# Six gate and up weight slots in place of four, and a smaller scratch for POOL's DMAs

### Which function is being tuned?

```python
xn = _layernorm(x, axis=-1)                # x: 16 x 2048 x 1024
s = _L0_attn_ref(xn, ...)                  # mix, r, w, k, v, g, chunked state, group norm, o_w
# _L0_ffn_ref:
wg = _dequant(w_gate, x.dtype)             # int32 weights, 3072 x 1024
wu = _dequant(w_up, x.dtype)
wd = _dequant(w_down, x.dtype)
gate = jnp.einsum('bsd,hd->bsh', x, wg)
up = jnp.einsum('bsd,hd->bsh', x, wu)
h = jax.nn.silu(gate) * up
ffn = jnp.einsum('bsh,dh->bsd', h, wd)
# the layer:
x = x + s * _silu(ffn)
```

### What does the change do?

The number of slots goes from 4 to 6. Which tiles cast a block and which load the kept copy stays as it was (the `4` in `LAST_CAST_GU` replaces the old value of `NGU`). The scratch that POOL's DMAs use for their descriptors is set to 8192 bytes for each partition, where the default is 16384; two more slots take 8192 bytes for each partition. From the second tile on, POOL issues the first six casts of the next tile at the end of a tile, where it issued four.

```diff
-NGU = 4
+NGU = 6
-LAST_CAST_GU = [3 if h < NGU else 2 + (h + h // 4) % 4 for h in range(NHC)]
+LAST_CAST_GU = [3 if h < 4 else 2 + (h + h // 4) % 4 for h in range(NHC)]
@@ build_program
-    nc = bass.Bass("TRN2", target_bir_lowering=False)
+    nc = bass.Bass("TRN2", target_bir_lowering=False,
+                   dynamic_dma_scratch_size=8192)
@@ pool_program
         for it in range(N_MT):
             nxt = it + 1 < N_MT
             if it:
-                for hc in range(4, 8):
+                for hc in range(4 if it == 1 else NGU, 8):
                     cast_gu(it, hc)
@@
             if nxt:
                 ln_rstd(it + 1, 0)
                 if it:
-                    for hc in range(4):
+                    for hc in range(NGU):
                         cast_gu(it + 1, hc)
```

### What does the profiler show before the change?

The page is one execution under the profiler, slowest core; times in us unless marked ns, Lnnn a source line. Parts: engine busy times, 40 slices in busy tenths (PEclk is TensorE's granted clock), DMA queues, the critical chain, the costliest instruction groups (busy, mean ns, idle before and its releaser), DMA issues.

```text
span 1710.7 us, 26681 instructions; the slowest of 8 cores (1694.2 to 1710.7 us)
## 1 busy us (share of the span) xinstructions
PE 1672.0 (98%) x9318; PEld 782.7 (46%) x9318; DVE 1087.4 (64%) x1847; ACT 484.4 (28%) x811; POOL 194.0 (11%) x405
## 2 busy tenths in 40 slices
PE   7999899999998999999999999999999999999998
PEld 4444444445443454444544445444554445444454
DVE  5565665757755577564775658648576484764756
ACT  2153111432114321152211532115311243211411
POOL 3112301112011120110100011000110001100000
PEclk9999899999999999999999999999999999999999
DMA  9999899996599767997446983557535464354412
GB/s 178 176 167 193 182 233 177 185 179 218 124 180 210 185 218 186 213 214 242 149 116 161 231 280 124 169 164 221 186 123 179 143 218 151 124 184 168 152 68 106
DMA packets 78833, 302.61 MB, mean 177 GB/s; under 512 B 10671, under 2 KB 15088, under 8 KB 73328
## 3 DMA queue, kind: packets, MB, share of 16 engines
q0 software_dynamic: 26912, 94.19, 34.1%
q10 hardware_dynamic: 25776, 124.85, 20.9%
q1 hardware_dynamic: 26016, 81.87, 13.5%
HBM read 346.82 MB, written 44.04 MB: 228 GB/s over the span
## 4 chain that ended last, share of the span: by engine, by line
PE 86%; DMA 9%; DVE 3%; DVEq 1%; issue 1%; POOL 0%; SPq 0%; ACT 0%; POOLq 0%; ACTq 0%
PE PB L1263 19%; PE PB L1268 18%; PE PB L1388 8%; PE PB L1377 8%; PE PB L1567 6%; PE PB L1544 6%; PE PB L1420 5%; DMA sb_gu<-w_gu 3%; PE PB L1489 3%; PE PB L1505 3%; DMA sb_wd<-kept_wd 2%; PE PB L1296 1%; DMA out<-sb_xin 1%; DMA sb_wd<-w_fd 1%; PE PB L1475 1%
## 5 line engine op out<-in xcount | busy, mean ns | idle before, releaser
L1263 PE MATMUL PB<-sb_xnT,sb_gu 128*128 128x512 bf16 x1536 | 366.8, 382 | 10.3 <-DMA sb_gu<-w_gu 8.2
L1268 PE MATMUL PB<-sb_xnT,sb_gu 128*128 128x512 bf16 x1536 | 363.5, 380 | 0.0
L938 DVE SCALAR_TENSOR_TENSOR sb_xin<-PB,sb_xb,sb_dT 128x512 bf16<-128x512 f32 x320 | 218.1, 744 | 167.8 <-PE PB L1296 161.2
L691 ACT ACTIVATE sb_scr<-PB 128x512 bf16<-128x512 f32 x192 | 113.8, 597 | 518.6 <-PE PB L1268 498.8
L1268 PEld LDWEIGHTS PB<-sb_xnT,sb_gu 128*128 128x128 bf16 x1536 | 150.6, 98 | 182.3 <-issue 1.9
L1263 PEld LDWEIGHTS PB<-sb_xnT,sb_gu 128*128 128x128 bf16 x1536 | 140.2, 98 | 198.4 <-issue 52.2
L870 DVE SCALAR_TENSOR_TENSOR sb_hall<-PB,sb_scr 128x512 bf16<-128x512 f32 x192 | 130.6, 684 | 115.0 <-ACT sb_scr L691 115.0
L1388 PE MATMUL PB<-sb_wd,sb_hall 128*128 128x512 bf16 x768 | 179.2, 382 | 7.6 <-DMA sb_wd<-w_fd 5.0
L1377 PE MATMUL PB<-sb_wd,sb_hall 128*128 128x512 bf16 x768 | 176.9, 380 | 1.0 <-DMA sb_wd<-kept_wd 0.9
L700 ACT ACTIVATE sb_wc<-PB 128x512 bf16<-128x512 f32 x64 | 38.2, 597 | 320.5 <-PE PB L1388 320.5
L461 POOL DMA_DIRECT2D sb_gu<-w_gu x106 | 57.6, 544 | 616.0 <-PE PB L1268 563.2
(11 more groups left out here) (162 smaller groups left out, 1699.6 us busy)
## 6 DMA issues: line engine op xcount, KB each, us to landing
sb_gu<-w_gu POOLq DMA_DIRECT2D x106, 512.0 KB, 10.9
sb_gu<-kept_gu ACTq DMA_DIRECT2D x86, 512.0 KB, 4.8
sb_wd<-kept_wd ACTq DMA_DIRECT2D x56, 768.0 KB, 7.0
sb_ring<-kept_ring ACTq DMA_DIRECT2D x34, 1024.0 KB, 6.8
sb_xin<-x SPq DMA_DIRECT2D x48, 512.0 KB, 7.3
kept_gu<-sb_gu SPq DMA_DIRECT2D x24, 512.0 KB, 8.8
sb_ring<-w_g POOLq DMA_DIRECT2D x20, 512.0 KB, 16.7
sb_ring<-w_v POOLq DMA_DIRECT2D x16, 512.0 KB, 12.5
```

Source lines behind the costliest of these rows:

```text
L691: e.activation(out=sb_scr[:, p, :], in_=GB[p][:], func=AF.Silu, bias=0.0, scale=INV127).then_inc(a_silu, 1)
L938: e.scalar_tensor_tensor(out=sb_xin[:, p, c, :], in0=PM[j][:], scalar=sb_xb[:, n, c:c + 1], in1=sb_dT[:, c, :], op0=ALU.add, op1=ALU.mult) ...
L1263: e.matmul(GB[p][:], sb_gu[:, sl, 0, c, :], sb_xnT[:, c, :], start=(c == 0), stop=(c == NC - 1))
L1268: i = e.matmul(UB[p][:], sb_gu[:, sl, 1, c, :], sb_xnT[:, c, :], start=(c == 0), stop=(c == NC - 1))
```

### How long did it take before?

| | before |
|---|---|
| time, median of 3 runs (lowest to highest) | 1714.02 us (1713.42 to 1718.28) |
| span of the profiled execution, slowest core | 1710.7 us |
| spans of the cores | 1694.2 to 1710.7 us |
| TensorE (PE) busy | 1672.0 us, 98% |
| VectorE (DVE) busy | 1087.4 us, 64% |
| ScalarE (ACT) busy | 484.4 us, 28% |
| GpSimd (POOL) busy | 194.0 us, 11% |
| POOL's casting DMA queue | 94.19 MB, 34.1% of the 16 engines' span |
| mean granted TensorE clock, core 0 | 0.991 |
| DMA busy share, first 230 us | 0.99 |
| casts `sb_gu<-w_gu` | 106 of 512 KB |
| loads `sb_gu<-kept_gu` | 86 of 512 KB |

### Did it help?

The edit hardly moved the run time (-0.4%).

The changed kernel takes 1708.59 us (median of 5 runs) against 1715.61 us for the kernel before (median of 5 runs). The ratio is 0.996, with a 95% interval of 0.9946 to 0.9974. It is faster by 0.4%. Some executions run in a slower state of the chip, in which half of the cores show a lower clock: the medians hold all executions, the ratios and intervals leave those out.

The account below looks back on a forecast made before the run. The prediction took the kernel as bound by TensorE, busy for 1672.0 of 1710.7 us, with only its idle time to win. It summed 1714 - 8 + 1.5 to about 1707.5 us, between 1699 and 1719.

Parts of the forecast that it names:

- the 6 to 8 us that TensorE waited for casts: Gate matmuls waiting for casts from w_gu, third and fourth tiles: 8.2 us on core 0, nearly all to be taken away.
- two blocks' time more: Six slots let a cast start two gate and up pairs earlier, at least 7.2 us, covering the longest wait of 4.3 us.
- The copies that keep finished weights: In the third and fourth tiles POOL also waits for these copies before refilling a slot, 48.5 us over seven waits.
- matmuls that run slower behind a wait: Matmuls right after a wait took 2.93 and 2.37 us against 1.83 and 1.74 usual; about 1 us more may return.
- What goes against the gain: Group norm chain, two early transfers and down-weight waits, entered in the sum as 1.5 us added.
- the group norm: The group norm chain may come later behind POOL's casts; no size of its own.
- the waits on the down weights: Waits of 5.0 and 2.6 us on the down weights may grow by one or two.
- two transfers that move early: Two more transfers of 512 KB move early at a tile's end; no size of its own.
- The way to the slower side that was named: Halved scratch lets fewer casts be under way; first two tiles' casts arrive late, about 1728 us; chance of slower 0.15.

### Why was the prediction right, and where its sum was off?

The forecast was 1707.5 us, with a chance of 0.53 for faster; measured were 1708.59 us against 1715.61 us, a ratio of 0.996 (0.9946 to 0.9974).

- **The main cause: casts may be issued two blocks earlier, so TensorE does not wait for them.** The forecast took away nearly all of the 6 to 8 us that TensorE waited for casts, because a cast would get two blocks' time more, at least 7.2 us. The mean wait of a core fell from 6.2 to 0.8 us. For the block with the longest wait, the time between the cast's issue and its matmuls grew from 16.3 to 25.8 us, by 9.5 us. With six slots kept, but each cast made to wait for the matmuls of the block four before it, the kernel took 1725.32 us, a ratio of 1.0023 (1.0012 to 1.0034) to the kernel before, and TensorE waited 10.3 us for casts in the mean. The smaller scratch, the places of the buffers and ScalarE's earlier loads were all still there, so none of them is the cause.
- **The copies that keep finished weights were mentioned beside this, and play no part.** POOL waited 48.5 us for them before and 9.5 us after on core 0, which looks like a cause. With only that wait put back at four blocks, POOL waited 73.7 us for copies on the slowest core, and the ratio to the kernel before was still 0.9959 (0.9945 to 0.9973), with 0.9 us of waits for casts in the mean. That kernel also issued four casts and not six at a tile's end, so this part of the diff isn't needed for the gain. A wait of an engine off the critical path cost nothing as long as the casts had the longer lead.
- **The clock.** The forecast counted about 1 us for matmuls that run slower behind a wait. That was too low: on core 0 the block of 16 matmuls behind the longest wait for a cast took 5.07 us from its start to that of the next work, that behind the last such wait 5.13 us (783.06 to 788.19 us), and such a block takes 3.45 us where nothing waits, so these two places alone lost 3.3 us. Over 6 us behind the longest wait the granted clock was 0.72, a mix of 1.2 and 2.4 GHz, and 1.00 in the changed kernel. It was 0.50, which is 1.2 GHz, for some microseconds behind waits of 4.34, 3.31 and 2.60 us, and stayed at 1.00 behind one of 1.72 us. The mean granted clock of the eight cores rose from 0.9945 to 0.9961, which is 0.0016 of 1700 us, about 2.7 us by a rough estimate. The Trainium skill, "TensorE: Matmul & The Clock Gate", section "Why this matters for your kernels", says that a long enough idle gap of TensorE between bursts of matmuls brings it back to half clock. The trace agrees for the three longer waits named here.
- **What goes against the gain was sized at 1.5 us and put in the wrong places.** The forecast named the group norm, the waits on the down weights, and two transfers that move early. VectorE's wait for POOL in the group norm is 57.2 us after and 56.3 us before. The waits on the down weights are 8.1 us after and 8.3 us before in the mean. Early transfers were the real item, but at another place than the tile's end that the forecast named: two casts at 228.3 us at the start of the second tile, ahead of an output store at 234.7 us, which then landed after 25.72 us and not 23.35 us. VectorE had to wait for it before it could write that buffer, and TensorE's wait for VectorE rose from 0.4 to 2.2 us in the mean and from 0.93 to 3.31 us on core 0, where slower matmuls added 2.6 us. With the casts held back in that tile alone the store took 23.7 to 24.8 us on the cores that start it after 233 us, where the changed kernel had 25.7 to 26.5 us, the mean wait was 1.5 us, and the ratio to the kernel before was 0.9928 (0.9916 to 0.994). The Trainium skill, "DMA: Bandwidth & Descriptors", section "Queues, rings and completion order", says that each DMA engine takes turns between the queues that have work; a store that lands later when POOL's queue is fuller agrees with that, but no run here shows the turns themselves.
- **The balance**, in means of the cores between the first two profiles: 5.4 us less wait for casts, about 2.7 us from the clock, 1.8 us more wait for VectorE; that is 6.3 us, and the mean span fell by 6.4 us. The clock's part is rough, so the match to a tenth says little.
- **How much of the hit was luck.** The forecast took 8 us away for waits and clock together and gave 1.5 us back. In the means the waits were worth 5.4 us, less than forecast, and the clock 2.7 us, more than forecast, which comes to 8.1 us; the 1.8 us that went against the gain had nearly the forecast size, for a reason that was not the named one. The forecast also took the waits of core 0 for what the slowest core would gain, and core 0 gained only 3.7 us of span. So the direction and the mechanism were foreseen, and that the sum came so near is in part errors that cancelled. One reading in it is a trifle off: it gives 1.83 us as usual for eight gate matmuls, and the rows it names show 1.89 us, which changes nothing.
- **The way to the slower side that was named did not happen.** It was that a halved scratch lets fewer casts be under way, at about 1728 us. With the scratch alone the kernel before took 1721.5 us beside 1722.15 us, a ratio of 0.9994 (0.9974 to 1.0015).

Left open: the two kernels whose casts waited for TensorE four blocks back were slightly slower than the kernel before (1.0019 and 1.0023, both intervals above 1), and nothing measured says why. The time that holding the second tile's casts back is worth is open too: the changed kernel measured again had a ratio of 0.9948 (0.9929 to 0.9967), whose interval reaches the 0.9928.

### What carries over to other kernels?

Measure a prefetch by its lead: the time from a transfer's issue to the first use, beside its landing time when the DMA engines are busiest, not the median landing. When TensorE is 98% busy, as here, a few microseconds of its waits are all that buffering can bring; waits of 2.6 us and more were worth more than their length, by the slower clock behind them, and one of 1.7 us was not. After deepening a prefetch, look for what else is in flight where the transfers moved to: here one store that guards a buffer paid for it, and holding back four casts at the start of the second tile brought TensorE's mean wait there from 2.2 to 1.5 us.

### What was not expected of the hardware?

- The median landing of a cast grew from 10.9 to 13.9 us, with the same 94.19 MB in the same number of packets. It goes with the earlier start and not with the slots: it was 10.9 to 12.0 us in the four kernels whose casts waited four blocks back, two of them with six slots, and 13.5 to 15.4 us in the four profiles with the longer lead (the slowest core of each). Why an earlier cast takes longer is not shown.
- Halving the scratch for POOL's DMAs to 8192 bytes for each partition in the kernel before changed nothing that can be measured (0.9994, 0.9974 to 1.0015), even in the first tile, where the DMA engines are 98 to 99% busy.
- A store of 512 KB from `sb_xin` takes 2.7 us from issue to landing by the median of the 16 in the kernel before; the one at the start of the second tile, beside the casts, took 17.8 to 27.9 us over all cores of the eight profiles.
